# Reordering the queues of an attention and expert kernel: beta, two variances, attended values, division

### Which function is being tuned?

```
h = concat([tokens(image patches), txt])              # 8 x (49 + 128) x 128
q, k, v = split(layernorm(h) @ W_qkv + b)              # 8 heads of 16
num, den = decayed causal linear attention of elu(q)+1, elu(k)+1, v
out = (num / den) @ W_out + b_out
h1 = h + layernorm(out) * ln_g + ln_b
x  = layernorm(h1)
aw = softmax(x @ attn_w + attn_b, over the sequence)   # pooling
g  = softmax(sum(x * aw) @ gate_w + gate_b); the top 2 of 8 experts, renormalised
y  = h1 + sum over the 2 experts of g * gelu(gelu(x @ w1 + b1) @ w2 + b2)
```

### What does the change do?

GpSimd adds beta to both halves of h first, ahead of its other work. The variances of the output projection of groups 1 and 2 go to bank 0, a score bank, and wait for its masked scores instead of the pooling exponentials; scores(6) waits until the first of them was read. TensorE runs attend ahead of denominators, center and the output projection, and project_out of groups 1 and 2 ahead of the pooling scores. VectorE divides ahead of score shifts, pooling and gates. In the transition several steps change places: the Gelu product down(0) goes ahead of spread_gates(1), the residual and the gate logits go ahead of the second weight fetch, and rstd_out(3) ahead of square_h1(2).

```diff
@@ -190,11 +190,15 @@
         GATE_AT = PER * SEQ
         SPREAD_AT = GATE_AT + EXPERTS
         GATE_BANKS = (VALUE, 3, POST_X, POST_X)
-        SPREAD_BANKS = (3, POST_Y, POST_X, POST_Y)
+        SPREAD_BANKS = (3, POST_X, POST_X, POST_Y)
 
         def post_x(g):
 
             return (POST_X, POST_Y, POST_X, VALUE)[g]
+
+        def out_var_bank(g):
+
+            return 0 if g in (1, 2) else post_y(g)
 
         def post_y(g):
 
@@ -402,19 +406,19 @@
 
             pool.wait_ge(decay_ready, 2)
             pool.wait_ge(masks_ready, 3)
+            add_beta(0)
+            add_beta(1)
             multiply_sums(0)
             mask_copies(0)
             multiply_sums(1)
             mask_copies(1)
             decay_keys(TEXT_B)
             mask_copies(2)
-            add_beta(0)
             mask_copies(3)
             multiply_sums(2)
             mask_copies(4)
             mask_copies(5)
             multiply_sums(3)
-            add_beta(1)
             mask_copies(6)
             mask_copies(7)
 
@@ -547,7 +551,7 @@
 
             def rstd_out(g):
                 act.wait_ge(out_var_done, g + 1)
-                nc.scalar.activation(sq2[:, g % 2, :], bank(post_y(g)), ACT.Ln, bias=eps_col[:, 0:1])\
+                nc.scalar.activation(sq2[:, g % 2, :], bank(out_var_bank(g)), ACT.Ln, bias=eps_col[:, 0:1])\
                     .then_inc(out_log, 1)
                 act.wait_ge(out_log, g + 1)
                 nc.scalar.activation(rstd2[:, g % 2, :], sq2[:, g % 2, :], ACT.Exp, scale=-0.5)\
@@ -622,8 +626,8 @@
             rstd_out(2)
             last = GROUPS - 1
             square_out(last)
+            rstd_out(last)
             square_h1(last - 1)
-            rstd_out(last)
             rstd_h1(last - 1)
 
             nc.scalar.preload_act_table(ACT.Gelu)
@@ -953,12 +957,12 @@
             elu_k(TEXT_B)
             mask(2)
             elu_q(IMG_B)
+            divide(1)
+            add_value_bias(3)
             pair_queries(IMG_B)
             elu_k(IMG_B)
+            mask(3)
             decay_keys(IMG_B)
-            divide(1)
-            add_value_bias(3)
-            mask(3)
             running_sums(4)
             running_sums(5)
             divide(2)
@@ -971,8 +975,8 @@
             running_sums(7)
             normalize_h1(0)
             mask(5)
+            divide(4)
             score_shifts(0)
-            divide(4)
             add_value_bias(6)
             pool_group(0)
             residual(1)
@@ -982,15 +986,13 @@
             gate_logits(0)
             normalize_h1(1)
             mask(7)
+            divide(6)
             score_shifts(1)
+            divide(7)
             gate_top(0)
-            divide(6)
+            residual(2)
+            keep_gates(0)
             pool_group(1)
-            keep_gates(0)
-            divide(7)
-            residual(2)
-            gate_logits(1)
-            shift_gates(1)
             last = GROUPS - 1
 
 
@@ -1021,16 +1023,18 @@
 
             dve.wait_ge(gates_ready, 2)
             fetch(0, 0)
+            residual(last)
+            gate_logits(1)
+            shift_gates(1)
             fetch(1, 1)
-            residual(last)
             normalize_h1(last - 1)
             sum_gates(1)
             gate_top(1)
-            score_shifts(last - 1)
             keep_gates(1)
             fetch(2, 2)
             fetch(3, 3)
             normalize_h1(last)
+            score_shifts(last - 1)
             score_shifts(last)
             pool_group(last - 1)
             gate_logits(last - 1)
@@ -1205,6 +1209,9 @@
                 else:
                     pe.wait_ge(masked, b)
                     pe.wait_ge(copied, b)
+                if b == 6:
+
+                    pe.wait_ge(out_log, 2)
                 for j in range(PAIRS):
                     mm(bank(j, 2 * SEQ), k_dec[row_group(j), at:at + LO], q_pair[row_group(j), :, at:at + SEQ],
                        start=True, stop=True)
@@ -1240,6 +1247,9 @@
                 if g == 0:
 
                     pe.wait_ge(k_parts_ready[IMG_B], 2)
+                elif g < GROUPS - 1:
+
+                    pe.wait_ge(h1_normed, g)
                 mm(bank(post_x(g)), w_out_c[:], gcols(att, g), start=True, stop=True).then_inc(out_done, 1)
 
             def variance_out(g):
@@ -1248,11 +1258,14 @@
                     pe.wait_ge(q_parts_ready[IMG_B], 2)
                 elif g < GROUPS - 1:
 
-                    pe.wait_ge(pool_exp_ready, PER * g)
-                mm(bank(post_y(g)), mean, sq2[:, g % 2, :], start=True, stop=True).then_inc(out_var_done, 1)
+                    pe.wait_ge(masked, (6, BATCH)[g - 1])
+                mm(bank(out_var_bank(g)), mean, sq2[:, g % 2, :], start=True, stop=True).then_inc(out_var_done, 1)
 
             def center_h1(g):
                 pe.wait_ge(h1_ready, g + 1)
+                if g in (1, 2):
+
+                    pe.wait_ge(pool_exp_ready, PER * g)
                 mm(bank(post_y(g)), center, gcols(h1, g), start=True, stop=True).then_inc(h1_centered, 1)
 
             def variance_h1(g):
@@ -1331,33 +1344,33 @@
             variance_out(0)
 
             scores(4)
+            attend(3)
             denominators(2)
             center_h1(0)
-            attend(3)
             values(5)
             variance_h1(0)
 
             scores(5)
+            attend(4)
+            project_out(1)
             pool_scores(0)
-            project_out(1)
-            attend(4)
+            variance_out(1)
             values(6)
-            variance_out(1)
 
             scores(6)
+            attend(5)
             denominators(3)
             center_h1(1)
-            attend(5)
             values(7)
             variance_h1(1)
             gates(0)
 
             scores(7)
+            attend(6)
+            project_out(2)
             pool_scores(1)
-            project_out(2)
-            attend(6)
+            attend(7)
             variance_out(2)
-            spread_gates(0)
             last = GROUPS - 1
 
             def up(u, k, b):
@@ -1381,25 +1394,26 @@
                               hid[k % 2][:, c, :], start=(c == 0), stop=(c == HID_CHUNKS - 1))
                 last.then_inc(down_done, 1)
 
-            attend(7)
-            gates(1)
             project_out(last)
             keep_warm(2, 2)
+            spread_gates(0)
+            variance_out(last)
             center_h1(last - 1)
-            variance_out(last)
             variance_h1(last - 1)
+            gates(1)
             up(0, 0, 0)
             pe.wait_ge(gate_logits_ready, 2)
             up(1, 1, 0)
             center_h1(last)
-            pool_scores(last - 1)
+            pe.wait_ge(h1_normed, GROUPS - 1)
+            down(0, 0)
+            variance_h1(last)
             spread_gates(1)
             pe.wait_ge(gates_ready, 4)
-            down(0, 0)
-            variance_h1(last)
+            pool_scores(last - 1)
             down(1, 1)
+            pool_scores(last)
             up(2, 2, 1)
-            pool_scores(last)
             up(3, 3, 1)
             gates(last - 1)
             down(2, 2)
```

### What did one profiled run look like?

One profiled execution on the slowest core, in us unless ns is written; L12 is line 12 of the kernel. 1 busy time (PEld: TensorE's weight loads), 2 busy tenths in 40 slices (PEclk: granted clock), 3 DMA queues, 4 the chain that ended last, 5 costly groups with the idle time before them and its releaser, 6 DMA issues.

```text
span 128.5 us, 2541 instructions
## 1 busy us (share of the span) xinstructions
PE 108.4 (84%) x842; PEld 85.1 (66%) x842; DVE 75.1 (58%) x226; ACT 77.0 (60%) x185; POOL 28.2 (22%) x42
## 2 busy tenths in 40 slices
PE   6996898778999598797986997964996899999990
PEld 6983665525676264454654685944995799999990
DVE  5012466959489966767487688360846655543321
ACT  2102669765996346649364499759562467677651
POOL 2003000002484984095140400005031000000000
PEclk9999999999999999999999999998599999999999
DMA  3998799000000000000000000000000010000000
GB/s 72 409 397 234 308 400 451 21 0 5 5 0 5 0 0 0 5 0 0 0 5 0 0 0 8 0 0 0 0 28 12 16 31 5 28 28 0 28 28 28
DMA packets 3082, 8.21 MB, mean 64 GB/s; under 512 B 256, under 2 KB 2304, under 8 KB 2944
## 3 DMA queue, kind: packets, MB, share of 16 engines
q1 hardware_dynamic: 1872, 6.96, 14.5%
q10 hardware_dynamic: 1200, 1.13, 2.6%
HBM read 7.36 MB, written 0.72 MB: 63 GB/s over the span
## 4 chain that ended last, share of the span: by engine, by line
PE 58%; DVE 20%; ACT 12%; issue 5%; DVEq 2%
PE ps L1073 58%; DVE q_pair L759 2%; DVE q_seq L845 2%; DVE q_exp L841 2%; DVE w_slots L1002 1%; DVEq L1001 1%; DVE k_seq L766 1%; DVE k_sum L850 1%; ACT qk_sum L572 1%; ACT L637 1%; ACT q_seq L455 1%; ACT sq L562 1%; ACT sq L550 1%; ACT q_exp L451 1%; ACT hid_slots L583 1%
## 5 line engine op out<-in xcount | busy, mean ns | idle before, releaser
L1073 PE MATMUL ps<-hid_slots,w_slots 128*128 128x177 f32 x128 | 22.7, 322 | 3.0 <-ACT hid_slots L583 2.5
L583 ACT ACTIVATE hid_slots<-ps,w_slots 128x177 f32<-128x177 f32 x64 | 20.9, 410 | 5.6 <-PE ps L1073 5.3
L1073 PE MATMUL ps<-k_sum,w_slots 128*128 128x177 f32 (+1 forms) x128 | 23.0, 326 | 0.0
L1073 PEld LDWEIGHTS ps<-hid_slots,w_slots 128*128 128x128 f32 x128 | 20.4, 194 | 3.5 <-ACT hid_slots L583 2.7
L1073 PEld LDWEIGHTS ps<-k_sum,w_slots 128*128 128x128 f32 x128 | 20.6, 198 | 0.9 <-DVE w_slots L1002 0.4
L1002 DVE COPY w_slots<-expert_w 128x1029 f32 x16 | 11.2, 698 | 10.5 <-DVE rden L1014 4.2
L647 ACT ACTIVATE eo_slots<-ps,w_slots 128x177 f32<-128x177 f32 x16 | 6.6, 414 | 8.3 <-PE ps L1073 7.0
L423 POOL TENSOR_TENSOR gl<-euler,gl 2x8 f32<-2x8 f32 x3 | 5.0, 1679 | 24.8 <-DVE gl L923 24.8
L1073 PE MATMUL ps<-sq,prm 128*128 128x354 f32 (+2 forms) x24 | 9.4, 475 | 1.0 <-ACT qk_sum L572 0.6
L397 POOL TENSOR_SCALAR_AFFINE_SELECT s_all<-s_all 128x256 f32<-128x256 f32 x16 | 7.7, 503 | 10.5 <-ACT s_all L531 10.5
L531 ACT ACTIVATE s_all<-ps 128x904 f32<-128x904 f32 x8 | 7.4, 922 | 3.3 <-PE ps L1073 3.3
(11 more groups left out here) (129 smaller groups left out, 177.5 us busy)
## 6 DMA issues: line engine op xcount, KB each, us to landing
expert_w<-experts SPq DMA_DIRECT2D x1, 4116.0 KB, 12.6
out<-rden SPq DMA_DIRECT2D x8, 88.5 KB, 1.7
prm<-params SPq DMA_DIRECT2D x1, 645.0 KB, 8.4
patch_in<-patches ACTq DMA_DIRECT2D x1, 588.0 KB, 5.2
patch_in<-patches SPq DMA_DIRECT2D x1, 588.0 KB, 7.0
h<-text ACTq DMA_DIRECT2D x2, 256.0 KB, 9.7
patch_w<-w_patch SPq DMA_DIRECT2D x1, 384.0 KB, 5.0
prm<-params SPq DMA_DIRECT2D x1, 351.5 KB, 5.8
```

The lines of the kernel that those rows point to most:

```text
L583: nc.scalar.activation(hid[k % 2][:, c, :], bank(2 * (k % 2) + c // 2, SEQ, at=(c % 2) * SEQ), ACT.Gelu, bias=w_fix[k][:, B1_AT + c:B1_AT ...
L1073: return nc.tensor.matmul(*args, **kw)
```

### How long did it take before?

| what | value |
|---|---|
| time, median of 3 runs | 130.16 us (129.99 to 130.64) |
| the profiled execution's own time | 130.58 us |
| its span in the profile | 128.5 us |
| PE, PEld, DVE, ACT, POOL busy | 84%, 66%, 58%, 60%, 22% |
| chain that ended last, by engine | PE 58%, DVE 20%, ACT 12%, issue 5% |

### What was expected?

No engine is full in attention; TensorE's in-order queue stops for VectorE's about once per batch item. 130.2 - 1.4 (attention gains less logarithm wait and late fetch) - 0.9 (clock) - about 0.3 (last moves) = 127.6 us, range 125.8 to 129.5.

### What happened to the run time?

The kernel now needs 1.3% less time.

| what | before | after |
|---|---|---|
| time, median of 20 runs each | 130.45 us (129.36 to 131.97) | 129.0 us (127.67 to 130.76) |
| ratio after to before | | 0.987, 95% interval 0.984 to 0.990 |
| profiled execution's own time, span | 130.58, 128.5 us | 127.89, 125.8 us |
| mean granted clock of the profiled execution | 0.987 | 1.00 |

The ratio leaves out the runs that lie over 1.5% above the fastest of their kernel (six of after, five of them at the same mean clock of 0.987 as most that stay, and one of before), the medians leave out none, so the ratio says 1.7 us and the medians 1.45 us. The profiled execution is one of only three of the 20 whose clock stayed at the full level throughout; its 2.7 us less of span is more than the change gains as a rule.

A forecast was written before the change was run, and what follows sets the result against it.

The forecast's parts named there:

- First term, the early division: Attention stage: with divide(1) first on VectorE, project_out(0) loses its 1.48 us wait and follows scores(3) at once; about 1.4 us gained.
- Second term, attended values ahead of the residual's layer norm: Attention stage: attend(3) and attend(5) fill the 0.58 and 0.70 us waits of center_h1(0) and center_h1(1); about 1.2 us gained.
- the new wait on the logarithm: Attention stage: scores(6) waits for group 1's logarithm, which ScalarE issues behind the pooling exponentials; 0.5 us lost.
- the early beta: Attention stage, GpSimd: adding beta early keeps the masks in time for the attended values moved first; no separate size given.
- The late second weight fetch: Transition: the fetch goes behind residual(3) and group 1's logits, partly hidden by the first expert's work; about 0.7 us lost.
- The last attended values and projection ahead of the gates: End of attention: the last attend and project_out moved ahead of gates; about 0.3 us gained.
- The clock: Behind the transition's stop: lower clock costs two blocks of eight matmul instructions 1.8 us; even odds of the higher, so 0.9 us.
- the strongest way to the other side: Logarithm wait and late fetch each open 1.5 us, swallowing gains; clock falls as before or longer: 131 us; slower given 0.08.

### Why was the prediction right, and which terms were off?

The prediction gave 127.6 us, in a range from 125.8 to 129.5, and faster at 0.82. The kernel went from 130.45 to 129.0 us, ratio 0.987 (0.984 to 0.990). Direction and range held; the gain of 2.6 us that was summed up came out at 1.45 us by the medians, 1.7 us by the ratio. The mechanism was right in the attention stage; the terms of the transition and of the clock were too hopeful, and 129.0 us lies 0.5 us inside the upper bound.

**The main cause is the order of the attention stage.** TensorE's queue there stopped for VectorE where other work was already possible. With the new order up to the last scores, these come 1.70 us earlier, counted from the first scores (32.32 us against 34.02), and with that half of the change alone the kernel took 129.1 us where the kernel before took 130.5 (ratio 0.992, interval 0.988 to 0.996). With the other half alone it took 130.8 us in four runs, so no gain was measured. At the full clock and with the new transition in both, the old attention order costs 1.8 us (two runs, 129.38 and 129.78, against three, 127.67 to 127.89).

**First term, the early division: 1.4 us predicted, 1.2 us measured.** The step was that the output projection of the first group waits 1.48 us for a division that stands behind three operations on the last image set. With the division alone put back, the 1.48 us wait returned, and 1.2 us were lost both at the last scores and at down(2), the product with which TensorE goes on after its stop in the transition, where ScalarE changes its function table. This is the largest single piece of the gain.

**Second term, attended values ahead of the residual's layer norm: 1.2 us predicted, less 0.5 us for the new wait on the logarithm.** The two waits of 0.58 and 0.70 us vanished as foreseen, and the new wait was named in the right place but mis-sized: the last but one scores stand 1.19 us, because ScalarE issues that logarithm behind the pooling exponentials. These had themselves waited 1.07 us for the score shifts, whose pooling scores the new order puts behind the attended values and the output projection on TensorE. ScalarE in the kernel after (timeline; L554 is the logarithm):
```profile
54.35 0.41 ACT L576 ACTIVATE qk_sum<-ps,score_bias 128x177 f32<-128x177 f32 x1 [1.07 <-DVE score_bias L864]
...
55.14 0.55 ACT L554 ACTIVATE sq<-ps,eps_col 128x354 f32<-128x354 f32 x1
```
What is left of this block is 1.70 - 1.2 = 0.5 us, where 0.7 was summed up; no run undid it alone. That the early beta is needed for it was overstated: with beta put back to its old places, the attended values wait 0.26 us, down(2) comes 0.36 us later, and at the full clock the time rose by 0.1 us, within the spread of the runs.

**The late second weight fetch: 0.7 us lost predicted, 0.77 us measured.** The second expert's first product waits 1.55 us for its weights. With the residual moved behind that fetch, the wait was 0.49 us and the way from the last scores to down(2) went from 25.87 to 25.06 us, which is that of the kernel before (25.10 us). The time with it, 128.56 us in four runs against 129.0, is lower but not clear of noise.

**The last attended values and projection ahead of the gates: 0.3 us predicted, nothing found.** Here the step itself failed: that an earlier output projection shortens the way behind it. In the trace of the kernel after, the last output projection does start 3.46 us earlier, counted from the first scores (66.48 - 28.74 against 70.73 - 29.53), but up(0) only 1.55 us (71.71 - 28.74 against 74.05 - 29.53): between them stand VectorE's gates, residual, pooling and first fetch, one after the other in its queue. Timeline, kernel before:
```profile
70.73 0.86 PE L1073 MATMUL ps<-att,w_out_c 128*128 128x354 f32 x2 [0.52 <-DVE att L833]
...
74.05 2.62 PE L1073 MATMUL ps<-k_sum,w_slots 128*128 128x177 f32 x16
```
Timeline, kernel after:
```profile
66.48 0.76 PE L1077 MATMUL ps<-att,w_out_c 128*128 128x354 f32 x2
...
71.71 1.47 PE L1077 MATMUL ps<-k_sum,w_slots 128*128 128x177 f32 x8
```
Behind up(0), the first expert's first product, comes the late second fetch, and down(2) is 0.93 us earlier. The whole old order, with the gates ahead of the divisions, put behind the new attention stage takes 25.17 us from the last scores to down(2), less than the new order's 25.87.

**The clock: price and odds both too high.** The prediction took 1.8 us as the price of the fall of TensorE's clock behind its stop before down(2), two blocks of eight matmul instructions at the lower level, and gave the higher one even odds, so 0.9 us. In the traces the fall costs 1.0 us: with four dummy products in that stop, the kernel before kept its full level behind it and its tail went from 39.85 to 38.80 us. The two blocks do take longer (2.25 and 2.30 us against 1.47 and 1.44), but at the full clock TensorE stands 0.41 us between them, so the block behind both starts 4.18 us after down(2) in the kernel before (92.83 - 88.65) and 3.16 us in the kernel after (90.09 - 86.93). The odds were 3 in 20: in three runs of the kernel after the clock stayed full, at 127.67 to 127.89 us; 16 runs at a mean clock of 0.987 have a median of 129.1 us.

The stop did get shorter, 1.95 us against 2.55, and it is the new transition that shortens it: it is 1.96 us with that half of the change alone and 2.56 us with the attention half alone. Without dummy products a full clock was seen only with the shorter stop: besides the three runs of the kernel after, in 2 of 4 with the transition half alone, in none of ten with the attention half alone, and in none of the 32 runs of the kernel before whose clock is known. So the new transition, as it is, pays 0.77 us for a chance of the full clock.

At the mean clock of 0.987 the kernel before has 130.2 us (median of 19 runs), so the reorder is worth 1.1 us there, and 0.8 us with dummy products in both. That stays below the 1.45 us of the medians. What remains is put down to the clock's rarer and shorter falls (0.974 or lower in 11 of 32 runs of the kernel before and in one of 20 of the kernel after; full in none and in three), but no run separates it, and the interval of the attention half alone overlaps that of the whole.

**What counted as the strongest way to the other side did happen in part.** Both gaps that it named opened, 1.19 and 1.55 us, but the gains ahead were not swallowed: the last scores still come 1.70 us earlier, and down(2) 0.93 us. Nor did the clock fall for longer: its mean was 0.987 or higher in 19 of 20 runs.

The stop itself is the end of a chain on ScalarE: the last pooling exponentials, the change of function table, and the Gelus that down(2) reads. Its rows in the kernel after (timeline):
```profile
84.06 0.20 ACT L576 ACTIVATION_READ_ACCUMULATOR qk_sum<-ps,score_bias 128x1 f32 x1
84.28 1.28 ACT L641 ACT_TABLE_LOAD   x1
...
85.57 1.30 ACT L587 ACTIVATE hid_slots<-ps,w_slots 128x177 f32<-128x177 f32 x4
```
The load takes 1.28 us and starts 0.02 us behind the last exponential's sum; the first Gelu starts at its end, and the four Gelus take 1.30 us more, to 86.87 us, right before down(2) at 86.93. The Trainium skill, "ScalarE: Activation LUTs", section "What ACT_TABLE_LOAD costs", gives about 1283 ns for the load, and the trace agrees; it adds a drain of about 1380 ns to every switch, and this trace shows none of that.

### What carries over to other kernels?

Where two engines run long queues in strict order, look for operations that wait while later ones in the same queue are ready; moving one small producer (here a division of 0.33 us) ahead of big ones on the engine that makes it was worth more than all the other moves together (1.2 us of the 1.70 in the attention stage). Follow a gain to the next place where several queues meet before you count it: 3.46 us at the last output projection were 1.55 us at the first expert's product and 0.93 us behind the stop. When a half is undone to see what it is worth, undo it on all engines together, since a mixture of two orders makes waits that neither has.

### What did the runs show of the hardware?

A stop of the same length is not enough to say whether TensorE's clock falls: behind 1.95 us it stayed at 1.00 in the profiled execution of the kernel after, and was 0.66 on average in the three microseconds behind the same 1.95 us with the residual moved. Nor is the price what the slower matmul instructions add up to: two blocks were 1.64 us longer in all (2.25 + 2.30 against 1.47 + 1.44) and the kernel lost 1.0 us in the traces. Four dummy products that cut the idle time of the kernel before to 1.16 us in one piece kept the full clock in seven of ten runs and gave 1.0 us back in the trace, though the product behind the stop started no earlier.
